# Relation layers of a graph network with the weights applied ahead of the edge sums

## The edit

The seven layers are one function, `layers`, with no loop over relations. In l21, l22 and l23 the rows are multiplied by a relation's weights first, the products are split into `h_hi` and `h_lo`, and the edge sums are taken of these. In l21 and l22 the sums come out transposed, in chunks of 128 output features, and are added into `acc`, scaled by `inv_cols`; the root product is computed in the same form, after the first relation's product; the relu of `acc` is the next layer's `g`. In l23 the sums come out as rows. `l21` still transposes its input, tile by tile, between products. The counts are summed by a matmul with 128 columns of ones. Products go through both halves of the output for each chunk of weights, where each half went through all chunks; weight buffers are released by chunk. Edge sums after a normalisation start on two chunks over the first four tiles, and the normalisation goes in four groups of tiles. `acc` shares memory with `h`.

```diff
-RING = 3
+RING = 4
-GROUPS = ((0, 1, 2), (3, 4))
+GROUPS = ((0, 1), (2,), (3,), (4,))
...
     @block.scalar
     def _(act):
...
+        def w_high(w, f):
+            n = w.first + f
+            act.wait_ge(w_loaded[n % RING], 16 * (n // RING + 1))
+            before = w.before
+            if before is not None and f < before.fc - 1:
+                act.wait_ge(w_used, before.used + f + 1)
+            elif before is not None and f == before.fc - 1:
+                act.wait_ge(*before.done)
+            nc.scalar.copy(w_hi[:, f, 0:w.width], w_raw[:, n % RING, 0:w.width]).then_inc(w_hi_ready, 1)
+        def product_high(layer, r, k):
+            act.wait_ge(layer.p_summed, r * NT + k + 1)
+            bank = k + 1 if layer is l21 and r == 0 else k
+            nc.scalar.copy(in_halves(h_hi[:, k, 0:layer.width]), out_rows(bank, layer.width)).then_inc(layer.y_hi_ready, 1)
...
+        def columns_high(layer, to):
+            w = to.w[0]
+            w_high(w, 3)
+            for f in range(layer.width // 128):
+                act.wait_ge(layer.acc_ready, added(layer, kinds - 1, f) + 1)
+                nc.scalar.activation(g_hi[:, f, :], acc[:, f, :], ACT.Relu).then_inc(to.g_hi_ready, 1)
+                if f in (1, 3):
+                    w_high(w, 4 + f // 2)
+                if f == 4 and w.fc > 6:
+                    w_high(w, 6)
...
     @block.vector
     def _(dve):
...
+        def product_low(layer, r, k):
+            dve.wait_ge(layer.y_hi_ready, r * NT + k + 1)
+            bank = k + 1 if layer is l21 and r == 0 else k
+            v.tensor_tensor(in_halves(h_lo[:, k, 0:layer.width]), out_rows(bank, layer.width),
+                            in_halves(h_hi[:, k, 0:layer.width]).bitcast(F32), ALU.subtract).then_inc(layer.y_ready, 1)
...
+        def take_columns(layer, r, f):
+            n = place_of(layer, r, f)
+            if r > 0 or f > 0:
+                dve.wait_ge(layer.acc_ready, added(layer, r, f))
+            dve.wait_ge(layer.e_summed, n + 1)
+            v.tensor_tensor(part[:], sums(n), inv_cols[:, r, :], ALU.mult).then_inc(layer.e_taken, 1)
+            dve.wait_ge(layer.e_taken, n + 1)
+            v.tensor_tensor(acc[:, f, :], acc[:, f, :], part[:], ALU.add).then_inc(layer.acc_ready, 1)
+        def columns_low(to, f):
+            dve.wait_ge(to.g_hi_ready, f + 1)
+            v.scalar_tensor_tensor(g_lo[:, f, :], acc[:, f, :], 0.0, g_hi[:, f, :].bitcast(F32), ALU.max, ALU.subtract)\
+                .then_inc(to.g_ready, 1)
+        def kind_columns(layer, r, w):
+            for f in range(layer.width // 128):
+                if f + 2 < w.fc:
+                    w_low(w, f + 2)
+                take_columns(layer, r, f)
+            for f in range(layer.width // 128 + 2, w.fc):
+                w_low(w, f)
+        def last_columns(layer, w, to):
+            fc = layer.width // 128
+            w_low(w, 2)
             for f in range(fc):
+                take_columns(layer, kinds - 1, f)
+                if f > 0:
+                    columns_low(to, f - 1)
+                if f == fc - 2:
+                    w_low(w, 3)
+            w_low(w, 4)
+            columns_low(to, fc - 1)
+            for f in range(5, w.fc):
+                w_low(w, f)
...
     @block.tensor
     def _(pe):
...
+        def sums_of_all(fc, first, free, wait_rows, summed):
+            for f in range(2):
+                free(f)
+                edge_sums(f, range(NT - 1), first + f, wait_rows if f == 0 else no_wait)
+            for f in range(2):
+                edge_sums(f, (NT - 1,), first + f, wait_rows if f == 0 else no_wait).then_inc(summed, 1)
+            for f in range(2, fc):
+                free(f)
+                edge_sums(f, range(NT), first + f, no_wait).then_inc(summed, 1)
...
+        def products(w, k, i, summed, g_ready=None):
+            half = w.width // 2
+            at = slice(column(k), column(k) + NP)
+            for f in range(w.fc):
+                if k == 0:
+                    if g_ready is not None:
+                        pe.wait_ge(g_ready, f + 1)
+                    pe.wait_ge(w_ready, w.first + f + 1)
+                for g, part_of_w in ((g_hi, w_hi), (g_hi, w_lo), (g_lo, w_hi)):
+                    for a_half in range(2):
+                        mm = t.matmul(ps_o[0:NP, i % 2, a_half, 0:half], g[:, f, at],
+                                      part_of_w[:, f, a_half * half:(a_half + 1) * half],
+                                      start=(f == 0 and g is g_hi and part_of_w is w_hi), stop=(f == w.fc - 1 and g is g_lo))
+                if k == NT - 1 and f < w.fc - 1:
+                    mm.then_inc(w_used, 1)
+            mm.then_inc(summed, 1)
...
+        def turn(k):
+            pe.wait_ge(l1b.rows_ready, k + 1)
+            if k >= 2:
+                pe.wait_ge(l21.g_ready, k - 1)
+            for f in range(l21.w[0].fc):
+                mm = t.transpose(ps_g[:, k % 2, f * 128:f * 128 + NP], h[:, k, f * 128:(f + 1) * 128], ident[0:NP, 0:NP])
+            mm.then_inc(l21.turned, 1)
+        def kind_products(layer, r):
+            for k in range(NT):
+                if layer is l21 and r == 0:
+                    pe.wait_ge(layer.g_ready, k + 1)
+                    if k < 2:
+                        pe.wait_ge(l1b.o_taken, NT - 1 + k)
+                if k >= 2:
+                    pe.wait_ge(layer.y_ready, r * NT + k - 1)
+                if layer is l21 and k == NT - 1:
+                    counts(r)
+                bank = k + 1 if layer is l21 and r == 0 else k
+                products(layer.w[r], k, bank, layer.p_summed, layer.g_ready if layer is not l21 and r == 0 else None)
+                if layer is l21 and r == 0 and k < NT - 2:
+                    turn(k + 2)
+        def counts(r):
+            pe.wait_ge(a_ready, copies(l21, r))
+            if r == 0:
+                pe.wait_ge(constants_ready, COPIES)
+            else:
+                pe.wait_ge(l21.e_taken, place_of(l21, r - 1, l21.width // 128))
+            for k in range(NT):
+                for p in range(2):
+                    at, cols = (LEFT, slice(0, PART[0])) if p == 0 else (BANK, slice(PART[0], NC))
+                    mm = t.matmul(ps_g[:, 1, at:at + PART[p]], ones[:], a[:, k, cols], start=(k == 0), stop=(k == NT - 1))
+            mm.then_inc(l21.counted, 1)
+        def root_columns(layer):
+            w = layer.root
+            if layer is l21:
+                pe.wait_ge(l21.counts_taken, 1)
+            for n in range(w.width // 128):
+                if n >= 2:
+                    pe.wait_ge(layer.e_taken, n - 1)
+                for f in range(w.fc):
+                    if n == 0:
+                        pe.wait_ge(w_ready, w.first + f + 1)
+                    for part_of_w, g in ((w_hi, g_hi), (w_hi, g_lo), (w_lo, g_hi)):
                         for p in range(2):
                             at, cols = (LEFT, slice(0, PART[0])) if p == 0 else (BANK, slice(PART[0], NC))
+                            mm = t.matmul(ps_g[:, n % 2, at:at + PART[p]], part_of_w[:, f, n * 128:(n + 1) * 128],
+                                          g[:, f, cols], start=(f == 0 and part_of_w is w_hi and g is g_hi),
+                                          stop=(f == w.fc - 1 and part_of_w is w_lo))
+                    if n == w.width // 128 - 1 and f < w.fc - 1:
+                        mm.then_inc(w_used, 1)
+                mm.then_inc(layer.e_summed, 1)
+        def kind_columns(layer, r):
+            pe.wait_ge(a_ready, copies(layer, r))
+            if layer is l21:
+                pe.wait_ge(l21.counts_taken, r + 1)
+            def free(f):
+                pe.wait_ge(layer.e_taken, place_of(layer, r, f) - 1)
+            def wait_rows(k):
+                pe.wait_ge(layer.y_ready, r * NT + k + 1)
+            sums_of_all(layer.width // 128, place_of(layer, r, 0), free, wait_rows, layer.e_summed)
+        def kind_rows(r):
+            half = dim // 2
+            def node_sums(i, tiles):
+                for k in tiles:
+                    if i == 0:
+                        pe.wait_ge(l23.y_ready, r * NT + k + 1)
+                    for rows in (h_hi, h_lo):
+                        for a_half in range(2):
+                            mm = t.matmul(ps_g[0:NP, i % 2, a_half * BANK:a_half * BANK + half],
+                                          a[:, k, column(i):column(i) + NP], rows[:, k, a_half * half:(a_half + 1) * half],
+                                          start=(k == 0 and rows is h_hi), stop=(k == NT - 1 and rows is h_lo))
+                return mm
+            pe.wait_ge(a_ready, copies(l23, r))
+            if r > 0:
+                pe.wait_ge(l23.e_taken, r * NT)
+            for i in range(2):
+                node_sums(i, range(NT - 1))
+            for i in range(2):
+                node_sums(i, (NT - 1,)).then_inc(l23.e_summed, 1)
+            for i in range(2, NT):
+                pe.wait_ge(l23.e_taken, r * NT + i - 1)
```

(236 more changed lines are left out.)

517 lines of the change are left out of this document (227 added, 290 removed).

## What the kernel has to compute

```python
h = relu(layernorm(x)); x = x + graph_encoder(h, 34 relations)      # ends in a GCN step, l0b
h = relu(layernorm(x)); x = x + gcn(relu(gcn(h, W1, b1)), W2, b2)   # l1a, l1b
h = relu(layernorm(x)); x = x + three_relation_layers(h)            # l21, l22, l23
h = relu(layernorm(x)); x = x + gcn(h, W, b)                        # l3

def three_relation_layers(x):                 # widths 896 -> 896 -> 768 -> 768
    h = concatenate([x, node_emb[node_type]], axis=-1)
    for i in (1, 2, 3):
        h = relu(rgcn_conv(h, src, dst, edge_type, w_rel[i], w_root[i], b[i]))
    return h

def rgcn_conv(h, src, dst, edge_type, w_rel, w_root, bias):
    xw = einsum('nd,rde->rne', h, w_rel)
    msg = xw[edge_type, src]
    count = segment_sum(one_hot(edge_type, 3), dst, num_nodes)
    inv = where(count > 0, 1.0 / maximum(count, 1.0), 0.0)
    agg = segment_sum(msg * inv[dst, edge_type][:, None], dst, num_nodes)
    return agg + h @ w_root + bias
```

## Where the time went without the edit

| what | value |
|---|---|
| median of three runs | 1765.81 us |
| profiled execution, its own time | 1763.43 us |
| profiled execution, span | 1761.7 us |
| mean granted TensorE clock, share of full | 0.95 |
| PE busy | 1655.2 us, 94% |
| PEld (weight load) busy | 1533.8 us, 87% |
| DVE busy | 957.3 us, 54% |
| ACT busy | 625.2 us, 35% |

### One profiled run, no edit

The page is one execution under the profiler, slowest core; times in us unless marked ns, Lnnn a source line. Parts: engine busy times, 40 slices in busy tenths (PEclk is TensorE's granted clock), DMA queues, the critical chain, the costliest instruction groups (busy, mean ns, idle before and its releaser), DMA issues.

```text
span 1761.7 us, 28833 instructions
## 1 busy us (share of the span) xinstructions
PE 1655.2 (94%) x10074; PEld 1533.8 (87%) x10075; DVE 957.3 (54%) x1443; ACT 625.2 (35%) x850; POOL 321.9 (18%) x282
## 2 busy tenths in 40 slices
PE   7987999989999999998589979999989999899988
PEld 4766888979999999887589969999989999899988
DVE  8766987866766676555464663133333323433362
ACT  5105555545555666552312231131132212222220
POOL 0203645533433444432000000000000000000000
PEclk7868999999999999999699989999989999999999
DMA  7206987877887889874411231121132112222201
GB/s 244 70 12 183 248 259 198 252 205 212 243 253 214 226 238 295 250 210 69 115 46 54 69 91 47 45 91 42 36 81 81 48 42 62 72 72 71 62 27 44
DMA packets 97915, 228.18 MB, mean 130 GB/s; under 512 B 11693, under 2 KB 37407, under 8 KB 97855
## 3 DMA queue, kind: packets, MB, share of 16 engines
q1 hardware_dynamic: 72785, 153.02, 27.3%
q0 software_dynamic: 21184, 71.94, 18.0%
q10 hardware_dynamic: 3885, 2.41, 0.5%
HBM read 187.95 MB, written 41.28 MB: 130 GB/s over the span
## 4 chain that ended last, share of the span: by engine, by line
PE 46%; DVE 3%; DMA 1%; ACT 1%; SPq 0%; issue 0%; DVEq 0%
PE layers_ps_g L548 14%; PE layers_ps_o L521 11%; PE layers_ps_o L523 11%; PE layers_ps_o L522 11%; DMA layers_w_raw<-in_L_gnn_w_root 1%; DVE layers_w_lo L387 1%; DMA layers_w_raw<-in_L_gnn_W_gcn 1%; DVE layers_g_lo L392 0%; PE layers_ps_g L572 0%; SPq L127 0%; ACT layers_w_hi L324 0%; DVE h_rows L406 0%; PE layers_ps_g L561 0%; DVE h_lo L456 0%; DVE layers_stats L88 0%
## 5 line engine op out<-in xcount | busy, mean ns | idle before, releaser
L521 PE MATMUL layers_ps_o<-layers_w_hi,layers_g_hi 128*125 128x384 f32 (+1 forms) x1040 | 361.0, 347 | 3.8 <-DVE layers_w_lo L387 3.8
L522 PE MATMUL layers_ps_o<-layers_w_lo,layers_g_hi 128*125 128x384 f32 (+1 forms) x1040 | 360.4, 346 | 0.0
L523 PE MATMUL layers_ps_o<-layers_w_hi,layers_g_lo 128*125 128x384 f32 (+1 forms) x1040 | 360.0, 346 | 0.0
L2009 PE MATMUL l_means_ps<-l_means_w_hi,l_means_g_hi 128*128 128x512 f32 (+1 forms) x912 | 237.8, 342 | 1.8 <-DVE l_means_g_lo L1867 1.8
L1644 ACT CAST l_means_w_hi<-w_raw 128x768 fp32r<-128x768 f32 x204 | 169.9, 837 | 186.2 <-PE l_means_ps L2009 183.1
L2009 PE MATMUL l_means_ps<-l_means_w_hi,l_means_g_lo 128*128 128x512 f32 (+1 forms) x912 | 235.1, 339 | 0.0
L2009 PE MATMUL l_means_ps<-l_means_w_lo,l_means_g_hi 128*128 128x512 f32 (+1 forms) x912 | 234.1, 338 | 0.0
L1856 DVE TENSOR_TENSOR l_means_w_lo<-w_raw,l_means_w_hi 128x768 fp32r<-128x768 f32 x204 | 186.3, 948 | 69.8 <-ACT l_means_w_hi L1644 69.5
L548 PE MATMUL layers_ps_g<-a,h_hi 125*128 125x316 f32 x840 | 196.9, 317 | 28.3 <-DVE h_lo L158 11.6
L521 PEld LDWEIGHTS layers_ps_o<-layers_w_hi,layers_g_hi 128*125 128x125 f32 x1040 | 193.8, 186 | 10.9 <-issue 5.6
L523 PEld LDWEIGHTS layers_ps_o<-layers_w_hi,layers_g_lo 128*125 128x125 f32 x1040 | 193.6, 186 | 5.4
(11 more groups left out here) (308 smaller groups left out, 2051.6 us busy)
## 6 DMA issues: line engine op xcount, KB each, us to landing
w_raw<-in_L_gnn_W_rel SPq DMA_DIRECT2D x204, 384.0 KB, 6.6
layers_w_raw<-in_L_gnn_w_rel SPq DMA_DIRECT2D x39, 384.0 KB, 3.3
layers_w_raw<-in_L_gnn_w_rel SPq DMA_DIRECT2D x21, 448.0 KB, 3.4
layers_a_raw<-adj SPq DMA_DIRECT2D x9, 769.0 KB
layers_w_raw<-in_L_gnn_W SPq DMA_DIRECT2D x18, 384.0 KB, 4.9
list_now<-targets SPq DMA_DIRECT2D x33, 192.0 KB
layers_w_raw<-in_L_gnn_w_root SPq DMA_DIRECT2D x13, 384.0 KB, 4.0
layers_w_raw<-in_L_gnn_w_root SPq DMA_DIRECT2D x7, 448.0 KB, 4.2
```

The source lines that it names most:

```text
L521: t.matmul(out, g_hi[:, f, rows], w_hi[:, f, cols], start=(f == 0), stop=False)
L522: t.matmul(out, g_hi[:, f, rows], w_lo[:, f, cols], start=False, stop=False)
L523: mm = t.matmul(out, g_lo[:, f, rows], w_hi[:, f, cols], start=False, stop=(f == fc - 1))
L2009: mm = t.matmul(ps_y[j][:, o0:o1], g[:, f, at], w[:, f, o0:o1], start=(f == 0 and opens and g is g_hi and w is w_hi), stop=(f == fc - 1 an ...
```

## Forecast, written ahead of the run

TensorE was taken to set the end, losing time at layer hand-overs. Edge sums 9.5, counts 3.2 and hand-overs 47, less 4.5 for splitting, gave 55 us; with a little from two other hand-overs, 1706 us, range 1688 to 1730.

## On the chip

The kernel now needs 2.3% less time.

The kernel after takes 1726.26 us, the median of four runs (1722.8 to 1727.37), against 1766.09 us for the kernel before on the same chip. The ratio is 0.9773, with a 95% interval of 0.9761 to 0.9785: 40 us faster. The time lies in the range forecast, 20 us above the likeliest case of 1706 us, so two thirds of the forecast gain came.

The account below looks back on a forecast made before the run.

Parts of the forecast that it names:

- Hand-overs into the second and third relation layer: TensorE between layers: no transposes, later root products and prefetched weights leave 3 us of each 17 us.
- Into the first relation layer: Hand-over into l21: the 35 transposes stay but are interleaved with products, so 8 of 23 us remain.
- Into the last layer: Hand-over into l3: normalisation tile by tile and sums started on four tiles leave 11 of 15 us.
- "little": The other two hand-overs: a little gain beyond the 55 us sum, given no size of its own in the prediction.
- Edge sums over six chunks: Second relation layer: six chunks instead of seven, three times, 60 matmuls less at 0.158 us each, 9.5 us.
- Counts: Relation counts: three times 2.63 us become three times ten matmuls, 3.2 us less.
- charge of 4.5 us for splitting the products: Relation steps: 0.5 us added on each of nine for splitting the products, 4.5 us against the gain.
- VectorE too slow for the column sums: VectorE's multiply and add take 5 us a chunk; TensorE waits 70 us over 39 chunks, 1781 us; slower: chance 0.04.

## Afterwards

### Why the prediction was right in direction and too large

The main cause of the 40 us is that TensorE hardly stops any more, and no longer falls to 1.2 GHz, between the layers that lead into and through the three relation layers. Beyond the products themselves, the hand-overs into l21, l22 and l23 took about 19.9, 14.6 and 12.6 us before; they take about 7.2, 0.3 and 0.3 us after: 39 of the 41 us between the two profiled spans. The granted clock around them was 0.63, 0.70 and 0.80 and is 1.00. (Into l21: 94.27 us less 31.57 and 42.83 us for its two products before; 83.01 us less the same products and 1.46 us of counts after.)

- **Hand-overs into the second and third relation layer: 28 us forecast, 26.6 us measured.** The size was right. The forecast named the transposes first, with later root products and weights fetched ahead beside them. The runs show that no single one carries it. With the transposes left out of the kernel before, it took 1763.44 us; with the loading and splitting of the root weights left out, 1759.55 us; with both left out, 1747.11 us, against 1766 us. Behind the last product stood two lines of work of about equal length, the transposes with their casts and subtractions, and the root weights, of which only three chunks were fetched ahead and none was split. The change removes both: the sums give the transposed input as chunks, and the next weights are split during the sums. The chunks matter: with the first products held until the whole input was split, the kernel after took 1738.43 us, and with products by half of the output instead of by weight chunk, and weight buffers given back later with it, 1740.61 us, against 1726.26 us.
- **Into the first relation layer: 15 us forecast, 12.7 us measured.** The transposes stay there and are spread between products, as forecast. TensorE still waits 2.5 us there for split weights. No run changes this hand-over alone, nor the fourth weight buffer, so what each is worth is not shown.
- **Into the last layer: 4 us less forecast, 2.4 us more measured; this step failed.** A normalisation tile by tile, with sums started on four tiles, was taken to shorten it. But VectorE falls behind there. In the kernel after it needs 7.3 us for one tile, from the add of the fourth tile to that of the fifth:

```profile
1649.82 0.95 DVE L720 TENSOR_TENSOR h_rows<-layers_ps_o,h_rows 125x768 f32<-125x768 f32 x1
...
1657.14 0.95 DVE L720 TENSOR_TENSOR h_rows<-layers_ps_o,h_rows 125x768 f32<-125x768 f32 x1
```

  TensorE makes a tile in 31.61 / 5 = 6.3 us and ends its last product at 1653.14 us, so the last tile's add starts 4.0 us later; in the kernel before it started 0.2 us after the product (1696.65 against 1696.45 us). The last subtraction of the normalised rows ends 11.4 us after the product, before 8.7 us. With two groups of tiles as before it is 8.6 us again and the sums of l3 take 26.66 instead of 27.72 us, but the kernel took 1722.7 us, not distinguishable from 1726.26. Most of the rest of the way to the 25.31 us of before goes with a new wait of 1.0 us: TensorE has summed two chunks side by side and cannot begin the third until VectorE has split the first. That is read from the waits; no run tests it.
- **A "little" of some 5 us from the hand-overs into the two GCN layers: it did not come, for the same reason.** After l0b VectorE needs 6.4 us for one tile (908.80 to 915.20 us, from the add of one tile to that of the next) against 6.3 us of TensorE, so it never gets ahead, and the last tile's own add, statistics, scale, cast and subtraction still come after the last product. The sums of l1a grew by 1.1 us, with the same new wait of 1.0 us. The stretch ahead of the layers is 1.5 us longer, but it differs by 3.4 us among kernels that are the same there.
- **Edge sums over six chunks: 9.5 us forecast, 7.0 us measured** (three times 20.51 us became 18.12, 18.22 and 18.20). The term was priced at 0.158 us a matmul from a stretch of 22.11 us in which TensorE did not wait but ran some 3 us at half its clock (0.50 granted from 1152 to 1154 us). The stretches at full clock give 20.51 / 140 = 0.147, which makes 8.8 us, and the new order adds a wait in each relation that costs 0.5 to 0.7 us.
- **Counts: 3.2 us forecast, 3.6 us measured** (three times 2.65 became 1.46, 1.47 and 1.46).
- **A charge of 4.5 us for splitting the products: 4.7 us measured, in other places, so the agreement is luck.** TensorE shows no wait for split products in the relation layers. The first layer's root product takes 45.36 us where a product of before took 42.83, with 1.9 us of waiting for split root weights. The row sums of l23 take 54.86 us in all where the edge sums took 52.70, with a wait of 0.4 us in each relation for VectorE to take the first sums.
- **VectorE too slow for the column sums, the danger named in the forecast: it did not come about.** Multiply and add take 0.812 and 0.816 us, and TensorE waits 2.2 us in all for the multiply.

Between the two profiled executions the time fell by 40.9 us, where the terms of the forecast add up to 60.2. The 19.3 us that did not come are 6.4 us at the last hand-over, 6.9 us at the GCN steps and the start (5 us forecast, 1.9 us the other way), 2.5 us in the edge sums, 2.3 us into l21, 1.4 us into l22 and l23 and 0.2 us in the charge, less 0.4 us that the counts gave beyond the forecast.

### What to carry to other kernels

When the slowest engine waits at a hand-over, list all that must happen between the last product and the next, not only what the wait is named after: lines of work that run side by side must all go before the time falls. Let the result of one layer come out in the form, and in the order of chunks, in which the next one uses it, and let that one begin on the first chunk. A pipeline that starts earlier gains nothing where the engine that feeds it needs as long for each tile as the consumer or longer, here 6.4 and 7.3 against 6.3 us.

### What the runs showed of the hardware that was not expected

A short stop costs more than itself: with both lines left out, TensorE stood for 2.1 us, resumed at full clock, and 1.5 us later ran some 3 us at 1.2 GHz, so the hand-over cost 3.7 to 3.8 us; a stop of 4.4 us cost 6.5 to 6.9 us. The clock also fell without a stop. In the kernel before, 25 matmuls of two columns for the counts of a relation took 2.65 us, and in one relation of three the edge sums behind them, with TensorE busy throughout, ran some 3 us at a granted clock of 0.50 and took 22.09 instead of 20.59 us. In the kernel after, whose counts are ten matmuls of 314 or 316 columns, no relation shows this. VectorE's reciprocal of 128 x 630 elements took 4.09 us, where a multiply of the same size took 0.81 us.
